# Local attention rewritten in 64x64 score blocks, with the query norm given to the exponential

## The chip, the core and the metric

The kernel runs on one core of a Trainium2 chip, and the metric is the time of one execution on the device in microseconds. A core has five engines that work side by side and hand data to each other by semaphores: TensorE (PE in the profile, its weight loads PEld), VectorE (DVE), ScalarE (ACT), GpSimd (POOL), and SyncE (SP), which here only issues DMAs. Each engine does its own instructions strictly in the order in which they are written.

## The reference, cut to what matters

The input is one sequence of 2048 tokens with 128 features. Two layers of local attention with a gated feed-forward part run first, then a causal multi-head attention over the whole sequence (called MLA below), then the same two layers again. The change is in the local attention, which is this:

```python
qkv = shift_token(x) @ wqkv                  # 8 heads of 64 for each of q, k, v
q = l2norm(q) * qs;  k = l2norm(k) * ksc
q, k = rotary_xpos(q, k)
# windows of 64 tokens: each window of queries sees its own keys and those of the window before
sim = jnp.einsum('bhwid,bhwjd->bhwij', bq * QK_SCALE, bk)
mask = (i < j) | (i > j + WINDOW) | (j == -1)
attn = jax.nn.softmax(jnp.where(mask, -big, sim), axis=-1)
out = jnp.einsum('bhwij,bhwjd->bhwid', attn, bv)
x = x + out @ wo
```

## The kernel before

The 2048 tokens are 16 tiles of 128 (T = 16), so a tile holds two windows of 64. There are four layers (L = 0, 1 before MLA, 2, 3 behind it), and each layer is a loop `attend(L, k)` over the tiles, followed by the feed-forward part in four groups of four tiles (`up`, `down`, `norm_T`, `shift_h`). Nothing schedules at run time: every engine has its own `attend`, written out by hand, in which tile k is at its scores and probabilities, tile k+1 at its key and value transposes and copies, and tile k+2 at its projection. What one call does on each engine is this:

- TensorE projects q and k (L1332) and v (L1322), transposes q (L1352) and k (L1366), computes scores for window w into bank 5+w (a mask product L1301 and four products of 128x128 over the pair of heads, L1305, on a query tile `qbd` that is half zeros), transposes the probabilities (L1342, L1358), multiplies by the values (L1374, L1382), and projects the output (L1314). L1396 transposes the x of the next tile.
- VectorE takes the row maxima (L1011, one for each window), scales q by its inverse norm (`scaled`, L993), inverts the sums (L1016, L1024), multiplies the probabilities by them (`normalised`, L999, twice), adds the projected output to x (L1020), does the rotary products (`rope`, L980 and L984, for q and for k), sums the squares for the norms (L1034), and copies k and half of the output out of PSUM (L1041, L1047).
- ScalarE computes eight exponentials of 128x128 (L748, each with a second instruction that reads the accumulated row sum), the squares of q and k (L755, L757), and the remaining copies out of PSUM (transposed probabilities L768 and L773, q L782 and L783, output L789, x L797 to L803, values three times L811 to L813).
- GpSimd adds the two rotary products (L567, L576), takes the power -1/2 of the norms (L572, L574) and scales k by its inverse norm (L582).

Every fp32 matrix product is two instructions in the trace. The functions that the diff touches follow with their line numbers.

## Time and profile before

| what | value |
|---|---|
| time before, median of 3 runs | 1359.63 us (1357.22 to 1363.37) |
| profiled execution | 1358.24 us, its span 1356.5 us, mean granted clock 0.951 |
| one tile of a steady attention loop | 9.84 us |
| first scores of layer 0, 1, 2, 3 | 33.28, 234.20, 958.16, 1159.59 us |
| first product of the feed-forward part of layer 0, 1, 2, 3 | 189.84, 391.22, 1115.23, 1316.65 us |

The span runs from the first to the last instruction of the core; the 1.7 us between it and the execution's own time lie around it. In rows of the timeline the first number is the start, the second how long the merged group of instructions lasted, and xN how many instructions it holds; the part in brackets is how long the engine sat idle before it and who released it. The distance between the starts of two groups on one engine says what a group costs there when nothing waits, since the recorded durations of neighbours overlap by some tens of nanoseconds.

### The profile page before, as it was taken

The page shows a single profiled execution, that of the slowest core. Times are in us where ns is not written, and L with a number is a line of the kernel's source. Part 1 is how long each engine was busy: PE and PEld are TensorE (multiplying, and loading weights), DVE is VectorE, ACT ScalarE, POOL GpSimd, SP SyncE. Part 2 cuts the span into 40 slices and gives each one's busy share as a digit, 9 for nine tenths or more (in the row PEclk, how much of TensorE's full clock was granted, in tenths as well). Part 3 has the DMA queues.
Part 4 walks back from the last instruction along what each step waited for, and adds up shares of the span by engine and source line. Part 5 has one row for each costly group of instructions (what it writes and reads, how often), then busy time and mean ns, then how long its engine had stood idle before and what let it go on. Part 6 is the DMA issues. An engine that isn't in the chain of part 4 may idle for free. (4 is left out here: it accounts for less than half of the span.)

```text
span 1356.5 us, 27499 instructions
## 1 busy us (share of the span) xinstructions
PE 1204.8 (89%) x9402; PEld 721.0 (53%) x9402; DVE 1152.2 (85%) x2249; ACT 994.3 (73%) x2717; POOL 652.9 (48%) x796
## 2 busy tenths in 40 slices
PE   3999998999996679898999999986899989899998
PEld 2667665676764354333333333321667666676765
DVE  7999987999977869689889999843899987999985
ACT  2889864999961555885878778884789883899972
POOL 4767644677634057321011332234767652777641
PEclk9999999999998768898999999996899999999999
DMA  7000000000000000000000100000000000000001
GB/s 227 1 2 2 1 1 1 1 2 1 1 1 5 1 2 2 1 2 1 1 2 1 64 2 2 2 2 1 1 1 1 2 1 1 1 1 1 2 2 31
DMA packets 12113, 12.90 MB, mean 10 GB/s; under 512 B 3133, under 2 KB 11175, under 8 KB 11719
## 3 DMA queue, kind: packets, MB, share of 16 engines
q1 hardware_dynamic: 11911, 11.02, 2.5%
q8 instruction: 76, 1.25, 0.4%
q14 instruction: 62, 0.51, 0.1%
q0 software_dynamic: 64, 0.13, 0.1%
HBM read 9.90 MB, written 1.05 MB: 8 GB/s over the span
## 5 line engine op out<-in xcount | busy, mean ns | idle before, releaser
L1247 DVE TENSOR_REDUCE arena<-banks 128x1 f32<-128x512 f32 (+3 forms) x640 | 344.0, 603 | 52.4 <-PE banks L1556 28.8
L918 ACT ACTIVATE arena<-banks 128x512 f32<-128x512 f32 (+3 forms) x640 | 294.1, 543 | 76.4 <-PE banks L1584 75.6
L574 POOL TENSOR_TENSOR arena<-arena,nhalf 128x16 f32<-128x16 f32 x64 | 187.4, 2928 | 5.3
L748 ACT ACTIVATE arena<-banks,arena 128x128 f32<-128x128 f32 x512 | 180.2, 378 | 12.2 <-DVE arena L1011 10.7
L1556 PE MATMUL banks<-arena 64*128 64x512 bf16 (+3 forms) x640 | 175.0, 371 | 11.3 <-DVE arena L1247 4.2
L1584 PE MATMUL banks<-arena 64*128 64x512 bf16 (+3 forms) x640 | 169.6, 363 | 17.2 <-DMA arena<-arena 9.4
L567 POOL TENSOR_TENSOR arena<-arena 128x512 f32<-128x512 f32 x64 | 82.0, 1281 | 190.7 <-DVE arena L984 190.7
L685 POOL TENSOR_SCALAR_AFFINE_SELECT arena<-arena 128x128 f32<-128x128 f32 x256 | 70.8, 294 | 210.2 <-ACT arena L918 206.3
L1600 PE MATMUL banks<-arena 128*16 128x512 f32 (+3 forms) x1280 | 152.6, 549 | 2.0 <-POOL arena L685 1.6
L1305 PEld LDWEIGHTS banks<-arena 128*128 128x128 f32 x1024 | 138.1, 195 | 4.8
L1305 PE MATMUL banks<-arena 128*128 128x128 f32 x1024 | 138.5, 278 | 0.0
L1332 PE MATMUL banks<-wqkv,arena 128*128 128x512 f32 x256 | 126.9, 620 | 4.0 <-DVE arena L984 2.3
L1584 PEld LDWEIGHTS banks<-arena 64*128 64x128 bf16 x640 | 47.2, 94 | 155.6 <-ACT arena L918 120.9
L999 DVE TENSOR_TENSOR arena<-arena 128x512 f32<-128x512 f32 x128 | 121.2, 947 | 2.3
L1011 DVE TENSOR_REDUCE arena<-banks 128x4 f32<-128x512 f32 x128 | 87.8, 691 | 29.6 <-PE banks L1305 28.7
L748 ACT ACTIVATION_READ_ACCUMULATOR arena<-banks,arena 128x1 f32 x512 | 110.3, 215 | 0.0
L993 DVE TENSOR_TENSOR arena<-arena 128x512 f32<-128x512 f32 x64 | 93.9, 1467 | 2.5 <-POOL arena L574 2.2
L980 DVE TENSOR_TENSOR arena<-banks,arena 128x512 f32<-128x512 f32 x128 | 87.4, 683 | 6.5 <-issue 4.3
L582 POOL TENSOR_TENSOR arena<-arena 128x512 f32<-128x512 f32 x64 | 86.5, 1351 | 5.0
L984 DVE TENSOR_TENSOR arena<-banks,arena 128x512 f32<-128x512 f32 x128 | 87.2, 681 | 0.0
L1332 PEld LDWEIGHTS banks<-wqkv,arena 128*128 128x128 f32 x256 | 50.3, 199 | 68.4 <-issue 66.1
L1556 PEld LDWEIGHTS banks<-arena 64*128 64x128 bf16 x640 | 53.6, 96 | 61.7 <-DVE arena L1247 29.5
(179 smaller groups left out, 2496.1 us busy)
## 6 DMA issues: line engine op xcount, KB each, us to landing
arena<-c_rot SPq DMA_DIRECT2D x1, 2048.0 KB, 8.6
wqkv<-L_ffn_wqkv SPq DMA_DIRECT2D x2, 768.0 KB, 6.8
arena<-c_rot SPq DMA_DIRECT2D x1, 1536.0 KB, 8.6
xm<-L_attn_x SPq DMA_DIRECT2D x2, 512.0 KB, 4.8
arena<-arena SPq DMA_DIRECT2D x64, 3.0 KB
out<-xm SPq DMA_DIRECT2D x4, 256.0 KB, 2.3
w<-L_ffn_w SPq DMA_DIRECT2D x2, 341.0 KB
arena<-c_rot SPq DMA_DIRECT2D x1, 512.0 KB, 5.6
```

The lines of the kernel that those rows point to most:

```text
L574: nc.gpsimd.tensor_tensor(rn[:, i % 2], ss[:, i % 2], nhalf[:, 0:16], ALU.pow).then_inc(s_qk_rnorm, 1)
L748: last = sc.activation(prob[:, w, p, :], psum[5 + w][:, p * P:(p + 1) * P], ACT.Exp, bias=nm[:, w, p:p + 1], accum_out=sm[:, w, p:p + 1])
L918: sc.activation(pb[:, n % 8, 0:w], psum[psB[n % 3]][:, 0:w], ACT.Exp).then_inc(s_b_exp, 1)
L993: ve.tensor_tensor(qk[:, 0:INNER].rearrange("p (h d) -> p h d", h=HEADS), ra[:, 0:INNER].rearrange("p (h d) -> p h d", h=HEADS), rn[:, t % ...
L999: ve.tensor_tensor(prob[:, w], prob[:, w], rs[:, w, :].unsqueeze(2).to_broadcast([P, PAIRS, P]), ALU.mult).then_inc(s_p_norm, 1)
L1011: ve.tensor_reduce(nm[:, w, :], psum[5 + w].rearrange("p (c k) -> p c k", c=PAIRS), AX.X, ALU.max, negate=True).then_inc(s_score_max, 1)
L1247: ve.tensor_reduce(mpart[:, 4 * CH[ch][0] + h, k, c:c + 1], psum[ring_bank[ev, n]][:, 0:w], AX.X, ALU.max).then_inc(s_a_max, 1)
L1305: last = te.matmul(psum[5 + w][:, p * P:(p + 1) * P], qbd[:, p, w, :], keys, start=False, stop=True, skip_group_check=True)
L1332: te.matmul(psum[c], hT[:, i % 2, 0:P], wqkv[:, L % DEPTH, c * INNER:(c + 1) * INNER], start=True, stop=True).then_inc(s_qk, 1)
L1556: ins = te.matmul(bank[:, 0:w], qst[c0][rows, k * P:(k + 1) * P], kst[c0][rows, 512 * c:512 * c + w], start=True, stop=not diag, skip_grou ...
L1584: last = te.matmul(psum[psB[n % 3]][:, 0:512 - lo], kst[c0][rows, j * P:(j + 1) * P], qst[c0][rows, 512 * q + lo:512 * (q + 1)], start=Tru ...
L1600: last = te.matmul(psum[BC][32 * h:32 * h + VW, lo:512], vv[:, j, 4 * g + h, :], pb[:, (4 * n + h) % 8, 0:512 - lo], start=j == 0, stop=j ...
```

## The change

The loop still runs over 16 tiles in four layers, but each engine's `attend(L, n)` is rewritten:

- Scores: head 2p+r now has its scores in bank 5+r, both windows in one bank (window w in partitions 64w to 64w+63). Each product takes 64 rows of the array (the half of r) and 64 columns (the half of w), 16 products of 64x64x128 for a tile in place of 8 of 128x128x128, on a plain transposed q (`qT`) in place of the half-empty `qbd`. Two mask products of 64 rows replace two of 128. Keys are kept in a ring of four tiles (`kT`) with a strip of the previous 64 keys ahead of it.
- Norms: q isn't scaled any more. The maximum of the raw scores is taken over both banks in one instruction (L1104), a small product with the inverse query norm gives the bias (L1107), and the exponential (L801) takes the inverse norm as its scale operand. q's two rotary products are added by GpSimd straight into the tile to be transposed.
- Sums: the probabilities aren't divided. The attended values come out with tokens in partitions (the transposed probabilities are now the stationary operand, L1509), are divided on VectorE on their way out of PSUM (L1117), transposed by TensorE (L1517, new) and copied by ScalarE (L832).
- Values: ScalarE copies them once (L816). The values of the window before are put in place by two DMAs for a tile, issued by SyncE (`previous_values`).
- Order and banks: q is squared and rotated ahead of k, and the shared banks are dealt out anew. The rotary tables of layers 1 and 3 are made by GpSimd, no longer by VectorE. The end of a layer's loop now overlaps with the first product of the feed-forward part: `up(L, 0, 0)` is issued in `attend(L, 16)`, ahead of the last tile's values and output projection.

The core of the diff (SyncE, GpSimd, ScalarE, VectorE, TensorE):

```diff
+                    K = T * L + t
+                    sp.wait_ge(s_v_ev, K + 1)
+                    if K > 1:
+                        sp.wait_ge(s_pv, K - 1)
+                    if t > 0:
+                        sp.dma_start(vm[0:64, t % 2], va[64:128, (t - 1) % 3]).then_inc(s_v_prev[t % 2], 16)
+                    sp.dma_start(vm[64:128, t % 2], va[0:64, t % 3]).then_inc(s_v_prev[t % 2], 16)
...
+                    pool.wait_ge(s_ssum, K + 2)
+                    nc.gpsimd.tensor_scalar(ss[:, (n + 1) % 4], ss[:, (n + 1) % 4], 1e-24, None, ALU.max).then_inc(s_ss_floor, 1)
+                    pool.wait_ge(s_ss_floor, K + 2)
+                    nc.gpsimd.tensor_tensor(rn[:, (n + 1) % 4], ss[:, (n + 1) % 4], nhalf[:, 0:16], ALU.pow).then_inc(s_qk_rnorm, 1)
+                    pool.wait_ge(s_k_sum, K + 2)
+                    pool.wait_ge(s_qk_rnorm, K + 2)
+                    if K >= 0:
+                        pool.wait_ge(s_k_T, K + 1)
+                    nc.gpsimd.tensor_tensor(qk[:, INNER:].rearrange("p (h d) -> p h d", h=HEADS), ra[:, INNER:].rearrange("p (h d) -> p h d", h=HEADS),
+                                            rn[:, (n + 1) % 4, HEADS:].unsqueeze(2).to_broadcast([P, HEADS, DH]), ALU.mult).then_inc(s_k_scaled, 1)
+                if 0 <= n + 2 < T:
+                    pool.wait_ge(s_q_rope, K + 3)
+                    if K + 2 > 0:
+                        pool.wait_ge(s_q_T, K + 2)
+                    nc.gpsimd.tensor_tensor(qk[:, 0:INNER], ra[:, 0:INNER], rb[:, 0:INNER], ALU.add).then_inc(s_q_sum, 1)
+                    pool.wait_ge(s_k_rope, K + 3)
+                    nc.gpsimd.tensor_tensor(ra[:, INNER:], ra[:, INNER:], rb[:, INNER:], ALU.add).then_inc(s_k_sum, 1)
...
-                if 0 <= k:
-                    for w in range(2):
-                        K2 = 2 * K + w
-                        act.wait_ge(s_score_max, K2 + 1)
-                        if K > 0:
-                            act.wait_ge(s_prob_T, K2 - 1)
-                        for p in range(PAIRS):
-                            last = sc.activation(prob[:, w, p, :], psum[5 + w][:, p * P:(p + 1) * P], ACT.Exp,
-                                                 bias=nm[:, w, p:p + 1], accum_out=sm[:, w, p:p + 1])
-                        last.then_inc(s_p_exp, 1)
...
+                for p in range(PAIRS):
+                    last = sc.activation(prob[:, r, p, :], psum[5 + r][:, p * P:(p + 1) * P], ACT.Exp, bias=nm[:, n % 2, r, p:p + 1],
+                                         scale=rn[:, n % 4, 2 * p + r:2 * p + r + 1], accum_out=sm[:, n % 2, r, p:p + 1])
+                return last
...
+                K = T * L + n
+                if 0 <= n - 2 < T:
+                    o_out(L, n - 2)
+                if 0 <= n - 1 < T:
+                    act.wait_ge(s_prob_T1, K)
+                    sc.copy(pT[:, 1].rearrange("p a b -> p (a b)"), psum[1]).then_inc(s_prob_Tev1, 1)
+                if 0 <= n + 1 < T:
+                    q_out(L, n + 1)
+                if 0 <= n + 2 < T:
+                    q_square(L, n + 2)
+                elif T <= n + 2 < T + 2:
+                    right_ev(L, n + 2 - T)
+                if 0 <= n < T:
+                    act.wait_ge(s_score_max, K + 1)
+                    exps(n, 0).then_inc(s_exp0, 1)
+                if 0 <= n + 2 < T:
+                    k_square(L, n + 2)
+                if 0 <= n < T:
+                    exps(n, 1).then_inc(s_exp1, 1)
+                if 0 <= n + 1 < T:
+                    v_out(L, n + 1)
+                elif T <= n + 1 < T + 2:
+                    norm_ev(L, n + 1 - T)
+                if 0 <= n < T:
+                    act.wait_ge(s_prob_T0, K + 1)
+                    sc.copy(pT[:, 0].rearrange("p a b -> p (a b)"), psum[0]).then_inc(s_prob_Tev0, 1)
+                if 0 <= n + 3 < T:
+                    h_out(L, n + 3)
...
-                if 0 <= k - 1:
-                    dve.wait_ge(s_proj, K)
-                    xt = xa[L % 2][:, k, :]
-                    ve.tensor_tensor(xt, psum[7][:, 0:DIM], xt, ALU.add).then_inc(s_attn_add, 1)
-                if 0 <= k < T:
-                    normalised(L, k, 0)
-                    dve.wait_ge(s_p_exp, 2 * K + 2)
-                    ve.reciprocal(rs[:, 1, :], sm[:, 1, :]).then_inc(s_p_recip, 1)
...
+                if 0 <= n - 1 < T:
+                    dve.wait_ge(s_exp1, K)
+                    ve.reciprocal(rs[:, (n - 1) % 2], sm[:, (n - 1) % 2]).then_inc(s_p_recip, 1)
+                if 0 <= n < T:
+                    dve.wait_ge(s_score, K + 1)
+                    ve.tensor_reduce(mx[:], banks[:, 5:7, :].rearrange("p r (c k) -> p r c k", c=PAIRS), AX.X, ALU.max, negate=True).then_inc(s_row_max, 1)
+                    dve.wait_ge(s_row_max, K + 1)
+                    dve.wait_ge(s_qk_rnorm, K + 1)
+                    ve.tensor_tensor(nm[:, n % 2], mx[:], rn[:, n % 4, 0:HEADS].rearrange("p (c r) -> p r c", r=2), ALU.mult).then_inc(s_score_max, 1)
+                if 0 <= n + 2 < T:
+                    q_rope(L, n + 2)
+                elif n + 2 == T:
+                    stats(L, 0)
+                elif n + 2 == T + 1:
+                    norm(L, 0)
+                if 0 <= n - 1 < T:
+                    dve.wait_ge(s_pv, K)
+                    dve.wait_ge(s_p_recip, K)
+                    ve.tensor_tensor(on[:].rearrange("p (c r d) -> p c r d", c=PAIRS, r=2), psum[3].rearrange("p (c r d) -> p c r d", c=PAIRS, r=2),
+                                     rs[:, (n - 1) % 2].rearrange("p r c -> p c r").unsqueeze(3).to_broadcast([P, PAIRS, 2, DH]), ALU.mult).then_inc(s_o_norm, 1)
+                if 0 <= n - 2 < T:
+                    add_out(L, n - 2)
+                if 0 <= n + 2 < T:
+                    k_rope(L, n + 2)
+                elif n + 2 == T + 1:
+                    stats(L, 1)
+                elif n + 2 == T + 2:
+                    norm(L, 1)
+                if 0 <= n + 1 < T:
+                    k_out(L, n + 1)
+                if 0 <= n + 2 < T:
+                    squares_sum(L, n + 2)
 
```

```diff
-                i = k + 2
-                K, Ki = T * L + k, T * L + i
-                if 0 <= k < T:
-                    pe.wait_ge(s_q_Tev, K + 1)
-                    pe.wait_ge(s_k_Tev, K + 1)
-                    if k == 0:
...
+            def scores(L, t):
+                K = T * L + t
+                pe.wait_ge(s_q_Tev, K + 1)
+                pe.wait_ge(s_k_Tev, K + 1)
+                if t == 0 and L % DEPTH:
...
+                halves = [slice(64 * r, 64 * r + 64) for r in range(2)]
+                for r in range(2):
+                    te.matmul(psum[5 + r], twice[halves[r], 0, :], wmask[halves[r], 0, :].unsqueeze(1).to_broadcast([64, PAIRS, P]),
+                              start=True, stop=False, skip_group_check=True)
+                if t == 0:
+                    for r in range(2):
+                        te.matmul(psum[5 + r], twice[halves[r], 1, :], wmask[halves[r], 1, :].unsqueeze(1).to_broadcast([64, PAIRS, P]),
+                                  start=False, stop=False, skip_group_check=True)
+                for p in range(PAIRS):
                     for w in range(2):
-                        if w and i < T:
-                            pe.wait_ge(s_h_T, Ki + 1)
-                        mask = wmask[:, 1 if w else (2 if k == 0 else 0), :].unsqueeze(1).to_broadcast([P, PAIRS, P])
-                        te.matmul(psum[5 + w], identb[:], mask, start=True, stop=False, skip_group_check=True)
...
-                        for p in range(PAIRS):
-                            flat = kring[:, p].rearrange("p h s q -> p (h s) q")
-                            keys = flat[:, u:u + 3:2, :] if w else (flat[:, 0:4:3, :] if u == 0 else flat[:, 1:3, :])
-                            last = te.matmul(psum[5 + w][:, p * P:(p + 1) * P], qbd[:, p, w, :], keys, start=False, stop=True, skip_group_check=True)
-                        last.then_inc(s_score, 1)
+                        for r in range(2):
+                            c = P * (t % KSLOT) + WIN * w
+                            last = te.matmul(psum[5 + r][halves[w], p * P:(p + 1) * P], qT[halves[r], t % 2, p, halves[w]], kT[halves[r], p, c:c + P],
+                                             start=False, stop=True, skip_group_check=True)
+                last.then_inc(s_score, 1)
...
+                for r in range(2):
+                    if r:
+                        pe.wait_ge(s_prob_Tev1, K + 1)
...
+                            h, rows = 2 * p + r, slice(64 * w, 64 * w + 64)
+                            v = va[:, t % 3] if w else vm[:, t % 2]
+                            last = te.matmul(psum[3][rows, h * DH:(h + 1) * DH], pT[:, r, p, rows], v[:, h * DH:(h + 1) * DH],
+                                             start=True, stop=True, skip_group_check=True)
+                last.then_inc(s_pv, 1)
```

TensorE in one steady tile of layer 0, before, from the first mask product to the first of the two value groups (L1382 and L1396 follow, and then the next tile's L1301):

```order
L1301 MATMUL banks<-masks,identb 128x512
L1305 MATMUL banks<-arena 128x128 x4
L1301 MATMUL banks<-masks,identb 128x512
L1305 MATMUL banks<-arena 128x128 x4
L1314 MATMUL banks<-wo,arena 128x128 x4
L1322 MATMUL banks<-wqkv,arena 128x512
L1332 MATMUL banks<-wqkv,arena 128x512 x2
L1342 MATMUL banks<-ident,arena 128x128 x4
L1352 MATMUL banks<-ident,arena 128x128 x4
L1358 MATMUL banks<-ident,arena 128x128 x4
L1366 MATMUL banks<-ident,arena 128x128 x4
L1374 MATMUL banks<-arena 64x64 x8
```

The same engine and place after the change, from the score products on (L1384, the two mask products, stands in front of them and comes next). L1414, L1423 and L1431 project q, k and v; L1509 are the values; L1530 the output projection; L1487 transposes probabilities, L1471 k, L1517 the attended values, L1447 x and L1458 q:

```order
L1394 MATMUL banks<-arena 64x128 x16
L1414 MATMUL banks<-wqkv,arena 128x512
L1423 MATMUL banks<-wqkv,arena 128x512
L1509 MATMUL banks<-arena 64x64 x16
L1530 MATMUL banks<-wo,arena 128x128 x4
L1431 MATMUL banks<-wqkv,arena 128x512
L1487 MATMUL banks<-ident,arena 128x128 x4
L1471 MATMUL banks<-ident,arena 128x128 x4
L1517 MATMUL banks<-ident,arena 128x128 x4
L1487 MATMUL banks<-ident,arena 128x128 x4
L1447 MATMUL banks<-ident,xa 128x128
L1458 MATMUL banks<-ident,arena 128x128 x4
```

The scores have shrunk from four groups to one, one transpose (L1517) is new, the transposes of probabilities come last but for x and q, and the q transpose of tile n+2 is the last thing ahead of the next tile's scores.

ScalarE in one steady tile of layer 0, before:

```order
L748 ACTIVATE arena<-banks,arena 128x128 x8
L755 ACTIVATE arena<-banks 128x512
L757 ACTIVATE arena<-banks 128x512
L768 COPY arena<-banks 128x512
L773 COPY arena<-banks 128x512
L782 COPY arena<-banks 64x8x64
L783 COPY arena<-banks 64x8x64
L789 COPY arena<-banks 128x4x64
L811 COPY arena<-banks 128x512
L812 COPY arena<-banks 64x512
L813 COPY arena<-banks 64x512
```

ScalarE in the same place after the change (L832 copies the output, L841 and L861 the probabilities, L808 q, L791 and L796 are the squares of q and k, L816 the values):

```order
L832 COPY arena<-banks 128x512
L841 COPY arena<-banks 128x512
L808 COPY arena<-banks 128x512
L791 ACTIVATE arena<-banks 128x512
L801 ACTIVATE arena<-banks,arena 128x128 x4
L796 ACTIVATE arena<-banks 128x512
L801 ACTIVATE arena<-banks,arena 128x128 x4
L816 COPY arena<-banks 128x512
L861 COPY arena<-banks 128x512
```

The eight exponentials are split by the square of k, and the copy of the values stands right behind them.

ScalarE at the end of layer 0 after the change, from the last tile's exponentials to the first gated product of the feed-forward part (L774 evicts the normalised input of a group, L871 is the Gelu with its table load):

```order
L801 ACTIVATE arena<-banks,arena 128x128 x8
L774 ACTIVATE arena<-banks,lb,lg 128x512
L861 COPY arena<-banks 128x512
L832 COPY arena<-banks 128x512
L841 COPY arena<-banks 128x512
L774 ACTIVATE arena<-banks,lb,lg 128x512
L871 ACT_TABLE_LOAD
L871 ACTIVATE arena<-banks,b 128x512
L832 COPY arena<-banks 128x512
```

TensorE at the same place (L1607 and L1610 are `up`, L1591 is `norm_T`; before the change all of the last tile's L1314 stood ahead of the first `up`):

```order
L1517 MATMUL banks<-ident,arena 128x128 x4
L1487 MATMUL banks<-ident,arena 128x128 x4
L1607 MATMUL banks<-arena,w 128x512
L1610 MATMUL banks<-arena,w 128x512
L1509 MATMUL banks<-arena 64x64 x16
L1530 MATMUL banks<-wo,arena 128x128 x4
L1591 MATMUL banks<-ident,arena 128x128 x4
L1517 MATMUL banks<-ident,arena 128x128 x4
L1530 MATMUL banks<-wo,arena 128x128 x4
L1607 MATMUL banks<-arena,w 128x512
L1610 MATMUL banks<-arena,w 128x512
```

The output projection of the last tile (L1530, second) waits for the copy L832 that ScalarE does behind the Gelu, and the second `up` stands behind it.

## Rows read from the trace of the kernel before

**Rows 1.** The page: busy time and share of the span of each engine

```profile
PE 1204.8 (89%) x9402; PEld 721.0 (53%) x9402; DVE 1152.2 (85%) x2249; ACT 994.3 (73%) x2717; POOL 652.9 (48%) x796
```

**Rows 2.** Timeline of one tile in layer 1: start, us, engine, line, operation

```profile
281.95 1.21 DVE L1034 TENSOR_REDUCE arena<-arena 128x16 f32<-128x1024 f32 x1
...
282.06 0.69 PE L1374 MATMUL banks<-arena 128*64 128x64 f32 x16
...
283.08 0.68 DVE L1041 COPY arena<-banks 128x512 f32<-128x512 f32 x1
...
283.14 0.33 PE L1396 MATMUL banks<-ident,xa 128*128 128x128 f32 x1
...
283.36 0.26 POOL L572 TENSOR_SCALAR arena<-arena 128x16 f32<-128x16 f32 x1
...
283.70 2.93 POOL L574 TENSOR_TENSOR arena<-arena,nhalf 128x16 f32<-128x16 f32 x1
...
283.91 0.38 PE L1301 MATMUL banks<-masks,identb 128*128 128x512 bf16 x1 [0.43 <-DVE arena L1041]
...
284.12 1.05 PE L1305 MATMUL banks<-arena 128*128 128x128 f32 x8
...
286.04 0.37 ACT L748 ACTIVATE arena<-banks,arena 128x128 f32<-128x128 f32 x1
286.12 1.05 PE L1314 MATMUL banks<-wo,arena 128*128 128x128 f32 x8
...
286.32 0.69 DVE L1011 TENSOR_REDUCE arena<-banks 128x4 f32<-128x512 f32 x1 [0.41 <-PE banks L1305]
...
286.93 1.48 DVE L993 TENSOR_TENSOR arena<-arena 128x512 f32<-128x512 f32 x1
...
287.01 1.02 PE L1322 MATMUL banks<-wqkv,arena 128*128 128x512 f32 x2
...
287.87 1.88 PE L1332 MATMUL banks<-wqkv,arena 128*128 128x512 f32 x4
...
287.94 1.37 POOL L582 TENSOR_TENSOR arena<-arena 128x512 f32<-128x512 f32 x1
...
288.93 0.60 ACT L755 ACTIVATE arena<-banks 128x512 f32<-128x512 f32 x1
...
290.41 0.60 PE L1352 MATMUL banks<-ident,arena 128*128 128x128 f32 x4
...
290.85 0.60 PE L1358 MATMUL banks<-ident,arena 128*128 128x128 f32 x4
...
291.79 1.21 DVE L1034 TENSOR_REDUCE arena<-arena 128x16 f32<-128x1024 f32 x1
```

**Rows 3.** Timeline of ScalarE at the end of layer 0's loop

```profile
185.15 0.81 ACT L726 ACTIVATE arena<-banks,lb,lg 128x512 f32<-128x512 f32 x1
185.82 0.41 ACT L735 COPY arena<-banks 128x256 f32<-128x256 f32 x1
```

**Rows 4.** Timeline in MLA: TensorE in four column groups, ScalarE without bias operand

```profile
701.00 1.05 PE L1600 MATMUL banks<-arena 128*16 128x512 f32 x8
...
702.40 2.06 ACT L918 ACTIVATE arena<-banks 128x512 f32<-128x512 f32 x4 [0.31 <-PE banks L1584]
```

**Rows 5.** Timeline around layers, and a window with granted clock (eighth figure from left)

```profile
213.69 1.02 PE L1429 MATMUL banks<-arena,w 128*128 128x512 f32 x2
...
234.20 0.50 PE L1301 MATMUL banks<-masks,identb 128*128 128x512 bf16 x1 [1.50 <-issue]
...
234.20:238.00 3.80, 3.80 (x18) 3.55 (x19) 1.78 (x3) 3.24 (x9) 3.80 (x2) 0.55 0.00 0
...
390.13 1.28 ACT L825 ACT_TABLE_LOAD   x1
...
391.22 1.02 PE L1429 MATMUL banks<-arena,w 128*128 128x512 f32 x2
...
393.38 1.02 PE L1429 MATMUL banks<-arena,w 128*128 128x512 f32 x2
```

More of the change, by code:

```diff
@@ L557, in layer @@
             def layer(L):
+                ahead = (L + 1) % DEPTH
                 if L % DEPTH == 0:
@@ L1628, in constants @@
     k = np.arange(P)[None, :]
-    even = np.where(k < WIN, k <= q, k >= q + WIN)
-    odd = (k >= q) & (k <= q + WIN)
-    first = (k < WIN) & (k <= q)
+    window = np.where(k < WIN, k >= q, k - WIN <= q)
+    own = k + 0 * q >= WIN
     BIG = np.float32(-1e30)
```

814 lines of the change are left out of this document (446 added, 368 removed).

## Prediction

> **What bounds the kernel now.** I read the page's busy times first. TensorE is at 89% and VectorE at 85% [rows 1], so neither gives way alone: a change of the period needs relief on both, or a shorter chain through both. Next comes the timeline of one steady tile [rows 2]. VectorE's L1034 starts at 281.95 and again at 291.79 us: a tile takes 9.84 us. The loop that closes in this time can be read off. The copy of k (L1041, 283.08) releases the first mask product at 283.91 (0.83 later; the bracket names L1041). From there it is 2.41 us to the second window's maximum, L1011 at 286.32, whose bracket names the scores L1305. VectorE then works without a gap until it comes to L1041 again at 292.92 (283.08 + 9.84): 6.60 us, with L993 as its longest piece, 1.48. 0.83 + 2.41 + 6.60 = 9.84. So VectorE's program plus the scores' latency is the bound.
>
> TensorE's own work in this tile is less. Scores of both windows take 283.91 to 286.12 = 2.21, of which a mask product is 0.21 (283.91 to 284.12) and a group of four products is then 2.21/2 - 0.21 = 0.89. L1314 takes 286.12 to 287.01 = 0.89, the projection of v 287.01 to 287.87 = 0.86, those of q and k twice that, 1.73. A group of four transposes takes 290.41 to 290.85 = 0.44, so four groups 1.76, and the single x transpose 0.11. The values take 282.06 to 283.14 = 1.08. Sum 8.64: 1.2 us a tile are idle, and TensorE is the next bound.
>
> **The change, engine by engine.** *VectorE* loses L993 (1.48) and the two normalisations, gains the division of the attended values (L1117, 512 elements out of PSUM, 0.68 as L1041), and takes one maximum over 1024 elements (1.21 by L1034) for two over 512 (0.69 each). The new L1107 is 8 elements; L1011 to L1034 gives 0.52 for 512 elements, so a fixed part of about 0.17, and I take 0.20. Together this is 3 us less and VectorE stops being a bound.
>
> *GpSimd* gets one more addition (1.37 as L582) a tile. Its chain from the end of the sums of squares is L572 to L574 0.34, the power 2.93, the scaling of k 1.37, and 0.2 for hand-overs: 4.85 in a tile of over 8. With two additions (2.7) its program is about 7.6 us, below TensorE's. The rotary tables go to it while it has nothing else in the feed-forward part; half of its span is idle [rows 1]. They cost nothing; without that cover they would delay a layer's first key by their few instructions, 1.4 us each.
>
> *TensorE.* The scores are 32 instructions of 128 columns. A group of four products is eight of them in 0.89, so 0.11 each, and if four blocks of the array run side by side they take 32 x 0.11 / 4 = 0.89. In MLA eight instructions of 512 columns on quarters of the array last 1.05 us [rows 4], hardly more than one full pair (1.02 for L1322, two instructions [rows 2]): blocks do run side by side. With the two masks also side by side (0.21) and about 0.1 for each turn into and out of the block shapes, the tile is 0.21 + 0.89 + 4 x 0.1 + 1.73 + 0.86 + 0.89 + 1.08 + five groups of transposes 2.20 + 0.11 = 8.37. I call it 8.3, since not every turn need cost. That is 1.1 less for the scores and 0.44 more for L1517.
>
> *ScalarE* copies less (the values once instead of three times), but each of its exponentials gets a second pointer operand, the scale. Now L748 to L755 is 286.04 to 288.93, 2.89 us for eight [rows 2], 0.36 each. What does a pointer cost? In MLA four exponentials of 512 without bias span 2.06; less the last one's 0.60 (L755) that is 0.49 from start to start [rows 4]. At the end of the layer an activation of the same size with both operands holds ScalarE from 185.15 to 185.82 = 0.67 [rows 3]. So two pointers cost 0.18, one 0.09, and eight exponentials 2.89 + 8 x 0.09 = 3.6. The lower bound is 2.89 (nothing), the upper 2.89 + 8 x 0.18 = 4.3. I take 3.6, as the rows have equal shapes. The Trainium skill, page "ScalarE: Activation LUTs", section "What ACT_TABLE_LOAD costs", says that each [128,1] pointer operand adds about 93 ns; by it the eight would take 0.74 more. The rows here agree at two pointers, and this speaks against the change, as the exponentials now stand on the path.
>
> *The new loop.* From the scores' start to the maximum: 0.21 + 0.89 + 0.1, and 0.2 of hand-over (2.41 - 2.21 before) = 1.40. Maximum 1.21, L1107 0.20, to ScalarE 0.14: 2.95. Eight exponentials 3.64 with k's square (0.60) in their midst: 4.24. ScalarE's copy of the values L816 (0.59, just under the 0.60 of L755) stands behind them, and the x transpose waits for it (both use bank 2): 0.72 with the hand-over. The x transpose (0.11), and behind it q's transpose (0.44) and a turn (0.09) stand ahead of the next scores. 2.95 + 4.24 + 0.72 + 0.64 = 8.55. TensorE alone gives 8.3, and both meet closely, so I take 8.6 for the tile: 1.24 less.
>
> The two DMAs for the previous window's values start after L816 and are needed at the values a tile later; SyncE has no other work in the loop, and I cost them at nothing. If they took more than some 8 us, each us over would stand on the loop.
>
> *End of a layer.* Before, from the first scores of layer 1 to the second `up` is 393.38 - 234.20 = 159.2 us [rows 5]. After: 14 tiles of 8.6 = 120.4; tile 14, with no projections of q and k behind it, 7.1; and the last tile. There, 2.95 + 3.64 + 0.15 = 6.7 to the end of the exponentials; L774 and L861 (0.67 as at 185.15 [rows 3], and 0.6), after which the first `up` (1.7) and the values (1.1) follow, to 11.1; L1517's input, the output projection, and the norm of group 1, to 13.7; then the copies L832, L841, L774, to 14.6; then, ahead of the last L832, the table load 1.28 [rows 5] and the Gelu 0.69: the last L832 ends at 17.7, the projection at 18.6. Sum 146.1: 13.1 less per layer, 52 over four. So of the 16 x 1.24 = 19.8 of the steady pitch, this end gives back some 7, mostly by idle TensorE time behind L832. Between `up(.,3,0)` and the scores of the next layer (213.69 to 234.20 = 20.5 [rows 5]) the start of the loop loses VectorE work; I take 19.0, so 1.5 twice = 3. The starts of layers 0 and 2 I leave alone (unknown; 0 to 2 each).
>
> *The clock.* The first scores of layer 1 come after a stretch with little TensorE work, and in 234.20 to 238.00 the granted clock is 0.55, near the lower of its two levels, 1.2 of 2.4 GHz; TensorE then takes up to twice as long [rows 5]. The new idle stretches at a layer's end (about 2 and 3 us) may do the same: at worst 1.7 us a layer; I put in 2 for all.
>
> **Sum**, against the profiled execution's 1358.24 (0.1% under the median of 1359.63): 1358.2 - 52 - 3 + 2 = 1305; on the median's scale 1306.
>
> **The rivals.**
> 1. *The second operand costs nothing.* For it: back-to-back activations overlap, and the two rows that price it are of another function and phase. The loop falls to 7.9 and TensorE decides: 8.3 a tile, 56 x 0.3 = 17 less, 1289.
> 2. *Hand-overs add up.* The loop crosses between engines six times, and 0.06 more each makes it 9.0: 56 x 0.4 = 22 more, 1328.
> 3. *Score blocks overlap only in pairs.* Then the scores take 1.8 in place of 0.9. The two rows of MLA are for column quarters with common rows, not for quadrants. The loop gets 0.9 more, 9.5 a tile, 56 x 0.9 = 50: 1355, no change.
> 4. *Slower: L1107 is held by GpSimd.* L993, VectorE's product of two SBUF tiles, takes 1.48 [rows 2], against 0.69 and 0.68 for 512 elements with one input out of PSUM. If such an instruction waits for a GpSimd one that is under way, L1107, the only one of this kind left and directly on the loop, waits up to the 1.37 of an addition each tile: 8.6 + 1.3 = 9.9, 56 x 1.3 = 73: 1378. Against it: at L1107, 2.6 us into the tile, I expect GpSimd in the power, which reads only 16 elements and need not hold anything (L1011 runs inside L574 in 0.69, though it has one input only). It decides from the point where the power ends before L1107 starts, or if the power holds it too. The Trainium skill, page "GPSIMD Engine Reference", section "Key points", says that GpSimd shares SBUF interfaces with VectorE instructions that have two SBUF inputs. L993's length fits it, but an inherent slowness of such products would too, and no row here parts them.
>
> The change could also fail to shorten anything because ScalarE becomes the bound by its whole program: two copies of probabilities, q, v and o (5 x 0.59), two squares (1.2), x (0.5), 3.64: 8.3. That is level with TensorE and inside the forecast.
>
> **How the numbers follow.** Forecast (8.4 to 8.75 a tile) 0.60, rival 1 0.20, rival 2 0.10, rival 3 0.05, rival 4 0.05. The low end, 1280, is rival 1 with better ends of layers (-9). The high end, 1337, is rival 2 with 9 more for the clock and the ends (MLA can enter its first products at another clock phase as well); outside are rivals 3 and 4 and tails, under 0.2. Half a per cent, 7 us, is about what a measurement of this kernel can tell from no change. Faster 0.90 (the first three and slivers are surely below 1353), same 0.05, slower 0.05.
>
> **What would show it.** The start-to-start time of L1394 in the steady tiles: 8.6, or 8.3 with TensorE gapless. L801: 0.45 from start to start; 0.36 is rival 1. The sixteen score products within 1.0 us of their first; 1.8 is rival 3. L1107 at 0.2 us; above 1 is rival 4. Idle time ahead of L1447 released by L816 in the forecast's loop. At the layer's end, idle time ahead of the last L1530, released by L832 behind the Gelu. The forecast is wrong at its root if VectorE or GpSimd has no idle time in the steady tile, or if L1509 waits for a DMA.

## The result, and the profile after

The changed kernel takes 1325.93 us (median of 4 runs, 1323.03 to 1326.7) against 1358.82 before; the ratio is 0.9746, with a 95% interval of 0.9725 to 0.9766. The forecast was 1306 with a range of 1280 to 1337: the sign and the range held, and the gain is 33 us where 53 were forecast. The profiled execution takes 1323.03 us, its span 1321.3; it is the fastest of the four, so traces are compared with 1323.0 and medians with 1325.9.

The page after, for [rows 1]:

```profile
PE 1181.3 (89%) x10690; PEld 683.2 (52%) x10690; DVE 973.7 (74%) x1945; ACT 908.6 (69%) x2461; POOL 657.9 (50%) x860
```

TensorE's share stays at 89% and VectorE's falls from 85% to 74%. The timeline of one steady tile of layer 1, from the scores to the next tile's scores, for [rows 2]:

```profile
270.16 1.10 PE L1394 MATMUL banks<-arena 64*64 64x128 f32 x32
...
271.19 1.13 PE L1414 MATMUL banks<-wqkv,arena 128*128 128x512 f32 x2
271.33 1.23 DVE L1104 TENSOR_REDUCE arena<-banks 128x8 f32<-128x1024 f32 x1 [0.88 <-PE banks L1394]
...
272.16 1.02 PE L1423 MATMUL banks<-wqkv,arena 128*128 128x512 f32 x2
...
272.59 0.17 DVE L1107 TENSOR_TENSOR arena<-arena 128x8 f32<-128x8 f32 x1
272.85 0.45 ACT L801 ACTIVATE arena<-banks,arena 128x128 f32<-128x128 f32 x1
...
273.11 1.15 PE L1509 MATMUL banks<-arena 128*64 128x64 f32 x32
...
273.29 0.46 ACT L801 ACTIVATE arena<-banks,arena 128x128 f32<-128x128 f32 x1
...
274.19 1.16 PE L1530 MATMUL banks<-wo,arena 128*128 128x128 f32 x8
...
275.19 1.02 PE L1431 MATMUL banks<-wqkv,arena 128*128 128x512 f32 x2
...
276.81 0.63 ACT L816 COPY arena<-banks 128x512 f32<-128x512 f32 x1
...
277.36 0.60 PE L1487 MATMUL banks<-ident,arena 128*128 128x128 f32 x4
...
277.79 0.27 PE L1447 MATMUL banks<-ident,xa 128*128 128x128 f32 x1
...
278.75 1.10 PE L1394 MATMUL banks<-arena 64*64 64x128 f32 x32
```

L1394 starts at 270.16 and again at 278.75: the tile takes 8.59 us, and the forecast had 8.6. No PE row here carries a wait for another engine; its groups follow each other without a gap. (The recorded durations of two such groups overlap by 0.16 us, more than the tens of nanoseconds said above: L1423 is recorded with 1.02 and holds the engine 0.86 where nothing slows it, so costs are read from start to start.) What stands between the starts is longer than forecast, though: 1.03 from L1394 to L1414 for score products worth about 0.9, then 0.97 to L1423 where 0.86 is a projection's own time, 0.95 from L1423 to L1509, 1.00 from L1530 to L1431 in place of 0.89. The x transpose L1447 starts at 277.79, 0.43 behind the transposes L1487, and not upon ScalarE's L816, whose copy is over at 277.44.

At the end of layer 0 the timeline of TensorE shows, from the last tile's scores on:

```profile
160.07 0.39 PE L1384 MATMUL banks<-masks 64*128 64x512 bf16 x2 [0.30 <-DVE arena L1087]
...
167.90 1.10 PE L1607 MATMUL banks<-arena,w 128*128 128x512 f32 x2 [0.53 <-ACT arena L774]
...
177.44 2.07 PE L1530 MATMUL banks<-wo,arena 128*128 128x128 f32 x8 [2.91 <-ACT arena L832]
179.30 1.91 PE L1607 MATMUL banks<-arena,w 128*128 128x512 f32 x2
181.01 1.91 PE L1610 MATMUL banks<-arena,w 128*128 128x512 f32 x2
```

and ScalarE in the same place:

```profile
174.93 1.28 ACT L871 ACT_TABLE_LOAD   x1
...
176.81 0.58 ACT L832 COPY arena<-banks 128x512 f32<-128x512 f32 x1
```

The table load stands ahead of the copy L832, with the Gelu between them, and TensorE waits 2.91 us for the copy, as the prediction said. The second `up` starts 19.2 us behind the last scores (forecast 18.6). What it did not say is seen in the durations: the projection takes 2.07 in place of 1.16 (the steady tile's), the two products of `up` 1.91 in place of 1.02. The windows of this stretch, with the granted clock in the eighth figure:

```profile
173.90:177.40 3.50, 0.63 (x6) 0.39 (x4) 0.39 (x1) 3.23 (x4) 0.00 (x0) 0.81 0.00 0
177.40:182.70 5.30, 5.26 (x12) 3.22 (x13) 0.65 (x2) 0.69 (x1) 0.00 (x0) 0.50 0.00 0
232.00:237.00 5.00, 4.94 (x44) 3.84 (x45) 1.64 (x4) 2.46 (x7) 4.32 (x4) 0.50 0.26 56
```

The clock falls in the idle stretch (1.00 until 175.90, 0.60 in the microsecond behind it, 0.50 from 176.90) and is then at its lower level, 1.2 of 2.4 GHz, for 5.3 us of nothing but work. All four layers' ends show this. The same is seen at the start of layer 1 (third window), where the timeline of TensorE reads:

```profile
223.25 0.39 PE L1384 MATMUL banks<-masks 64*128 64x512 bf16 x2 [0.83 <-ACT arena L808]
...
234.18 0.61 PE L1384 MATMUL banks<-masks 64*128 64x512 bf16 x2
234.71 1.99 PE L1394 MATMUL banks<-arena 64*64 64x128 f32 x32
...
244.06 0.39 PE L1384 MATMUL banks<-masks 64*128 64x512 bf16 x2
```

The first tile takes 10.93 us (223.25 to 234.18), the second 9.88 (234.18 to 244.06), of which the low clock holds 0.9 at L1394 alone (1.99 in place of 1.10).

### The profile page after: what moved, and what is told of

Its sections match the earlier page's. It is cut to its first block and busy times, and to the rows that moved or that the text cites. A ratio compares the mean times of both kernels' runs of the same rounds, so it can differ in the third digit from the quotient of the medians.

```text
span 1321.3 us, 29306 instructions
## 1 busy us (share of the span) xinstructions
PE 1181.3 (89%) x10690; PEld 683.2 (52%) x10690; DVE 973.7 (74%) x1945; ACT 908.6 (69%) x2461; POOL 657.9 (50%) x860
## 5 line engine op out<-in xcount | busy, mean ns | idle before, releaser
L801 ACT ACTIVATE arena<-banks,arena 128x128 f32<-128x128 f32 x512 | 228.5, 475 | 0.5
L1104 DVE TENSOR_REDUCE arena<-banks 128x8 f32<-128x1024 f32 x64 | 78.4, 1226 | 57.5 <-PE banks L1394 57.5
L801 ACT ACTIVATION_READ_ACCUMULATOR arena<-banks,arena 128x1 f32 x512 | 113.5, 222 | 0.0
L610 POOL TENSOR_TENSOR arena<-arena 128x512 f32<-128x512 f32 x64 | 81.8, 1278 | 48.2 <-DVE arena L1056 48.2
L608 POOL TENSOR_TENSOR arena<-arena 128x512 f32<-128x512 f32 x64 | 81.6, 1275 | 25.3 <-DVE arena L1056 25.3
L1487 PE MATMUL banks<-ident,arena 128*128 128x128 f32 x512 | 78.8, 277 | 14.5 <-ACT arena L801 14.5
L1509 PEld LDWEIGHTS banks<-arena 128*64 128x64 f32 x2048 | 64.9, 137 | 45.1 <-issue 45.1
L1530 PE MATMUL banks<-wo,arena 128*128 128x128 f32 x512 | 77.8, 297 | 11.6 <-ACT arena L832 11.6
L791 ACT ACTIVATE arena<-banks 128x512 f32<-128x512 f32 x64 | 38.3, 598 | 72.5 <-PE banks L1414 72.5
L1056 DVE TENSOR_TENSOR arena<-banks,arena 128x512 f32<-128x512 f32 x128 | 87.4, 682 | 0.0
L1487 PEld LDWEIGHTS banks<-ident,arena 128*128 128x128 f32 x512 | 61.1, 142 | 50.5 <-issue 27.5
L1183 DVE SCALAR_TENSOR_TENSOR arena<-banks,b,arena 128x512 f32<-128x512 f32 x48 | 36.1, 752 | 63.5 <-PE banks L1621 21.8
```

The lines of the kernel that those rows point to most:

```text
L610: nc.gpsimd.tensor_tensor(ra[:, INNER:], ra[:, INNER:], rb[:, INNER:], ALU.add).then_inc(s_k_sum, 1)
L801: last = sc.activation(prob[:, r, p, :], psum[5 + r][:, p * P:(p + 1) * P], ACT.Exp, bias=nm[:, n % 2, r, p:p + 1], scale=rn[:, n % 4, 2 * ...
L1056: return ve.tensor_tensor(o2, other, ts, ALU.mult)
L1487: last = te.transpose(psum[r][:, p * P:(p + 1) * P], prob[:, r, p, :], ident[:])
L1530: last = te.matmul(psum[1][:, 0:DIM], oT[:, t % 2, p, :], wo[:, L % DEPTH, p, :], start=p == 0, stop=p == PAIRS - 1)
```

## The experiments

All start from the kernel after the change.

**What bounds the steady tile.** Three kernels: a constant as scale of the exponentials; half an output projection; both.

```diff
-                                         scale=rn[:, n % 4, 2 * p + r:2 * p + r + 1], accum_out=...
+                                         scale=0.03, accum_out=...
```
```diff
-                for p in range(PAIRS):
-                    last = te.matmul(psum[1][:, 0:DIM], ..., start=p == 0, stop=p == PAIRS - 1)
+                for p in range(2):
+                    last = te.matmul(psum[1][:, 0:DIM], ..., start=p == 0, stop=p == 1)
```

> The exponentials take the constant 0.03 as scale in place of the inverse query norm (the output is another one). Both theories expect one pointer operand less to shorten L801 from about 0.435 to 0.36 us from start to start. Theory A, TensorE's own program is the bound of the steady tile: it stays at 8.59 us, the time at about 1321 to 1326. Theory B, the forecast's loop through scores, maximum, eight exponentials, copy of the values and x transpose: the tile falls by about 0.3 to 8.3, and the time by about 17 us.

> The output projection takes two of its four products of a tile (half of the attended values is left out of the sum), which is 0.44 us less for TensorE and nothing less for ScalarE or VectorE. Theory A (TensorE's program is the bound): the tile falls to about 8.15, or to where the loop of theory B binds. Theory B (the loop through the exponentials): the tile stays at 8.55 to 8.6, as the projection stands beside the exponentials.

> Both edits, a constant scale and half an output projection. Theory A: as with half a projection alone if no other loop is near, 8.15. Theory B: as with the constant scale alone, 8.3, or TensorE's 8.15. If either edit alone leaves the tile at 8.59 and both lower it, the two bounds are level, and each alone hides the other.

They took 1315.05, 1309.80 and 1287.63 us (one run each; the kernel before took 1359.99 beside them). With the constant scale, ScalarE's and TensorE's timelines show

```profile
270.14 0.36 ACT L801 ACTIVATE arena<-banks,arena 128x128 f32<-128x128 f32 x1
...
270.49 0.37 ACT L801 ACTIVATE arena<-banks,arena 128x128 f32<-128x128 f32 x1
```

```profile
284.32 0.39 PE L1384 MATMUL banks<-masks 64*128 64x512 bf16 x2
...
292.92 0.39 PE L1384 MATMUL banks<-masks 64*128 64x512 bf16 x2
```

so an exponential comes every 0.35 us (0.44 after the change), and the tile is 8.60 as before: the second operand costs 0.09 and is hidden. With half a projection, and then with both edits, TensorE's timelines show

```profile
275.51 0.39 PE L1384 MATMUL banks<-masks 64*128 64x512 bf16 x2
...
283.87 0.39 PE L1384 MATMUL banks<-masks 64*128 64x512 bf16 x2
...
291.04 0.42 PEld L1487 LDWEIGHTS banks<-ident,arena 128*128 128x128 f32 x4 [0.18 <-ACT arena L801]
```

```profile
283.81 0.39 PE L1384 MATMUL banks<-masks 64*128 64x512 bf16 x2
...
291.96 0.39 PE L1384 MATMUL banks<-masks 64*128 64x512 bf16 x2
```

that is 8.36 and 8.15. Taking 0.44 from TensorE gives only 0.24, and all of it once the exponentials are shorter. So TensorE's program is 8.59, the loop through the exponentials 8.36, and theory A holds. With half a projection the wait that the loop makes stands at the second transposes of probabilities: their weight load L1487 is released by the exponentials L801, and not L1447 by L816. This loop does not bind in the steady tile of the kernel as it is; it does in the second tile of a layer, which has no output projection yet: 8.35 us in layers 0 and 2, and 7.70 with the constant scale. From there comes most of the 11 us that the constant scale gains (8.0 between the two profiled executions): in its trace the first two tiles of the four layers are 6.4 us shorter together, and at the end of each layer the first `up` starts 7.1 us behind the last scores, not 7.8.

**What the score blocks cost.** The sixteen products twice, and in another order:

```diff
+                for _ in range(2):
                     for p in range(PAIRS):
                         for w in range(2):
                             for r in range(2):
```
```diff
-                for p in range(PAIRS):
-                    for w in range(2):
-                        for r in range(2):
+                for r in range(2):
+                    for w in range(2):
+                        for p in range(PAIRS):
```

> Every score product is issued twice (the scores come out doubled ahead of the mask). What the 32 more instructions add to a tile is what the score products cost: 0.9 us if four 64x64 blocks run side by side as forecast (tile 9.45), 1.8 if only two do (10.3), 3.5 if none.

> The sixteen score products of a tile in another order: both windows and all pairs of one half of the rows first, then the other half, where before neighbours took turns between the halves. If neighbours of the same rows can't run side by side with each other, only blocks of two different column halves can, and they come four apart: the score products take 1.7 us or more in place of 0.9, a tile 9.4 or more. If any order overlaps, the tile stays at 8.59.

The first took 1384.35 us, the second 1434.18 (one run each). Their timelines, L1384 in the first, the scores and what follows them in the second:

```profile
281.04 0.39 PE L1384 MATMUL banks<-masks 64*128 64x512 bf16 x2
...
290.51 0.39 PE L1384 MATMUL banks<-masks 64*128 64x512 bf16 x2
```

```profile
285.55 2.56 PE L1394 MATMUL banks<-arena 64*64 64x128 f32 x32
288.04 1.12 PE L1414 MATMUL banks<-wqkv,arena 128*128 128x512 f32 x2
```

Doubled products make the tile 9.47, 0.88 more: 32 more instructions cost a quarter of the 0.11 each that the prediction read for one alone, so they run four abreast, and rival 3 is refuted. In the other order the same 32 instructions take 2.49 us (285.55 to 288.04) in place of 1.03 and the tile is 10.05 (up to 10.45 elsewhere in this trace). In the order of the change, neighbours in the program use different rows of the array and write different banks; in the other order four products in a row use the same block and the same bank. Which of these makes the difference this run does not part. The gain of the small blocks hangs on the order of three loops, and in the wrong one this change is slower than the kernel before (1434.18 against 1361.00 beside it).

**Turns between shapes.** The values right behind the scores:

```diff
                 if 0 <= n < T:
                     scores(L, n)
+                if 0 <= n - 1 < T - 2:
+                    values(L, n - 1)
                 if 0 <= n + 2 < T:
                     project_q(L, n + 2)
...
-                if 0 <= n - 1 < T:
+                if T - 2 <= n - 1 < T:
                     values(L, n - 1)
```

> The value products stand right behind the scores, ahead of the projections of q and k, and the squares of q and k each one place later on ScalarE, so that TensorE turns once less into and out of its block shapes (three stretches of other shapes become two). If a turn costs 0.1 to 0.25 us of TensorE's time, as the rows after the change suggest (L1414 follows L1394 by 1.03, L1423 follows L1414 by 0.97 where 0.86 is the product's own), the tile falls to 8.3 to 8.4, where the loop through the exponentials binds (8.35). Rival: the projection of q is 1.1 us later for VectorE and GpSimd, whose chain to q's transpose then sets the tile, 8.7 to 9.5.

1383.79 us (one run), the rival's way and beyond its 8.7 to 9.5 for the tile. TensorE's timeline:

```profile
292.92 1.02 PE L1423 MATMUL banks<-wqkv,arena 128*128 128x512 f32 x2
293.78 1.05 PE L1530 MATMUL banks<-wo,arena 128*128 128x128 f32 x8
294.67 1.02 PE L1431 MATMUL banks<-wqkv,arena 128*128 128x512 f32 x2
296.36 0.63 PE L1487 MATMUL banks<-ident,arena 128*128 128x128 f32 x4 [0.67 <-DVE arena L1056]
```

L1423 to L1530 is 0.86 now and L1530 to L1431 0.89, each 0.1 less than from L1423 and L1530 to what followed them before: a turn does cost 0.1, twice. But L1487 now waits 0.67 for VectorE's rotary product L1056, which had to wait for q, and the scores wait for the copy of k: the tile is 9.63, and 9.96 every fourth time. The order that the change chose pays the turns and hides the chain.

**The end of a layer.** Three kernels, timed in 4 runs each. Fill the idle stretch with thrown-away work; move ScalarE's copy; reorder the whole end.

```diff
+                if n == T:
+                    pe.wait_ge(s_exp1, T * (L + 1))
+                    for _ in range(3):
+                        te.matmul(psum[5], w1[:, L % DEPTH, 0:P], hnT[:, 0], start=True, stop=True)
```
```diff
+                o_out(L, T - 1)
                 gelu(L, 0, 0)
-                o_out(L, T - 1)
```
```diff
 ScalarE
                 gelu(L, 0, 0)
+                norm_ev(L, 1)
                 o_out(L, T - 1)
 TensorE (VectorE's norm(L, 1) likewise goes ahead of L1117)
                     up(L, 0, 0)
+                    norm_T(L, 1)
...
-                project_o(L, T - 1)
...
                     up(L, g, 1)
+                    if g == 0:
+                        project_o(L, T - 1)
```

> Three products of 128x512 (2.6 us of TensorE work, thrown away) are put in the idle 2.9 us ahead of the last output projection of each layer; no other instruction moves. Theory A, the idle stretch lets the clock fall, and that costs 0.9 at L1530, 0.85 each at the next L1607 and L1610: the granted clock stays at full speed there, the time is 4 x 2.6 = 10 us less. Rival, the clock falls whatever TensorE does there, or for what it did earlier: no change in the time, or up to 1 us a layer more.

> ScalarE copies the last tile's output (L832) ahead of the first Gelu and its table load, one instruction moved and nothing else. Theory A (idle time and what it does to the clock): the wait ahead of the last L1530 falls from 2.9 to about 1.1, the granted clock stays higher, and the time is between 4 x 1.8 = 7 (the clock falls all the same) and 4 x 4.4 = 18 us less. Rival (the Gelu is late then, and what waits for it takes the gain back): the third up product starts as late as now, and the time is less by under 3 us.

> At the end of a layer the norm of group 1 goes ahead of the division of the last tile but one on VectorE, its transpose goes right behind the first up product on TensorE, the second up product ahead of the last output projection, and ScalarE evicts the norm behind the Gelu. Theory A: TensorE has no long wait left from the last scores on; the second up starts about 12.5 us behind the last tile's scores in place of 19.2, the third about 17 in place of 23.6, and the time is 4 x 6 to 7.5 = 24 to 30 us less, about 1298. Rival (the Gelu and the products of its gate, not the output projection, set the pace of this stretch): under 3 us a layer, above 1312.

| kernel | median us | ratio to before, 95% |
|---|---|---|
| after | 1325.93 | 0.9746 (0.9725 to 0.9766) |
| end filled | 1313.88 | 0.9658 (0.9625 to 0.9691) |
| copy first | 1306.29 | 0.9602 (0.9576 to 0.9629) |
| end reordered | 1295.85 | 0.9525 (0.9486 to 0.9564) |

With the end filled, TensorE's timeline and the same window as above:

```profile
177.44 1.16 PE L1530 MATMUL banks<-wo,arena 128*128 128x128 f32 x8 [0.33 <-ACT arena L832]
```

```profile
177.40:182.70 5.30, 5.26 (x20) 3.27 (x21) 2.39 (x9) 1.68 (x3) 0.00 (x0) 1.00 0.00 0
```

L1530 still starts at 177.44, since nothing was moved, and it takes 1.16 at a granted clock of 1.00. 12 us are gained by giving TensorE useless work, against 10 expected (9.1 between the two profiled executions): the low clock came from the idle stretch, and the rival (it falls anyway) is refuted. With the copy first the wait is the 0.9 that is left, and at the end of layer 0 the clock stays up:

```profile
175.63 1.16 PE L1530 MATMUL banks<-wo,arena 128*128 128x128 f32 x8 [0.91 <-ACT arena L832]
```

20 us less, a little above the 7 to 18 expected. The Gelu, which is now later, delays nothing: the third `up` starts 18.95 us behind the last scores in place of 23.62. The clock stays up in three of the four layers only. At the end of layer 3 the same wait of 0.91, at 1265.53, is followed by an L1530 of 1.58 and an L1607 of 1.91, so even this wait, 2 us behind one of 1.41, is not safe. With the whole end reordered (VectorE's norm now goes ahead of the division of the last tile, not of the last but one as the expectation has it) the last scores and the second `up` are

```profile
160.56 0.39 PE L1385 MATMUL banks<-masks 64*128 64x512 bf16 x2 [0.30 <-DVE arena L1088]
...
173.37 1.02 PE L1609 MATMUL banks<-arena,w 128*128 128x512 f32 x2
```

12.8 us apart in place of 19.2, and 30 us are gained, the upper end of the 24 to 30 expected.

**The start of layers 1 and 3.**

```diff
+                if n == 0 and L % DEPTH:
+                    filler(L, 2)          # two products of 128x512 into bank 3; filler(L, 1) behind transpose_k
                 if 0 <= n < T:
                     transpose_p(L, n, 0)
```

> At the first tile of layers 1 and 3, three thrown-away products of 128x512 fill the idle 2.15 and 1.08 us before and behind the first two transposes. Theory A (the idle time lets the clock fall, and the slow products of the second tile come from it): the second tile falls from 9.9 to about 8.4, the first stays at 10.9 or falls by 0.7, and the time is 3 to 4 us less. Rival (the pipeline's filling, not the clock, makes these two tiles long): no change within 1 us.

1318.94 us (4 runs), ratio 0.9698 (0.9672 to 0.9725). The interval just touches that of the kernel after. In its trace the second tile is 8.35 in both layers, as expected, but in layer 1 the low clock now lies in the first tile:

```profile
224.89 0.39 PE L1384 MATMUL banks<-masks 64*128 64x512 bf16 x2 [0.83 <-ACT arena L808]
...
225.56 1.98 PE L1394 MATMUL banks<-arena 64*64 64x128 f32 x32
...
236.46 0.39 PE L1384 MATMUL banks<-masks 64*128 64x512 bf16 x2
```

(11.57 us in place of 10.93). Over both layers the first two tiles are 3.4 us shorter; that the median fell by 7 is more than these tiles explain, and between the two profiled executions it is 1.6. With the copy first, layer 1 had its second tile at 8.35 without any filler, while layer 3 had 10.93 and 9.84. And a start moves where nothing was edited: the first two tiles of layer 0 take 8.57 + 8.35 in the trace after the change and 9.51 + 9.05 in this one, where the second L1487 (1.11) and the scores behind it (1.45) are slow. So where the clock is low at a start hangs on more than the idle time in it, and what the filler is worth is not settled.

**Both, as the best version.**

> The reordered end of the layer together with the three thrown-away products at the first tile of layers 1 and 3. If the two gains are of different places and add up: 30 us for the end and 6 to 7 for the start, about 1290. If the start only gained because the clock had been low shortly before (the slow end of the layer), the fill adds nothing to the reordered end, 1296, or costs up to 1 us.

The reordered end together with the filler takes 1289.35 us (6 runs, 1287.33 to 1296.13), ratio 0.9500 (0.9475 to 0.9525): 36.6 us below the kernel after. The interval overlaps that of the reordered end alone, so the end's 30 us are shown and the filler's share on top of it isn't.

**A product of two SBUF tiles beside GpSimd** (rival 4's mechanism). Two thrown-away products of this kind on VectorE:

```diff
+                if a:
+                    link(ve.tensor_tensor(ra[:, INNER:2 * INNER], wqkv[:, 0, 0:INNER], wqkv[:, 0, INNER:2 * INNER], ALU.mult))
+                else:
+                    link(ve.tensor_tensor(ra[:, 0:INNER], wqkv[:, 0, 0:INNER], wqkv[:, 0, INNER:2 * INNER], ALU.mult))
```

> VectorE gets two thrown-away products of 128x512 with both inputs in SBUF: one ahead of q's rotary products, while GpSimd is in its power (L596), one ahead of k's, while GpSimd is in its addition (L608). Rival 4 of the prediction says that such an instruction is held while GpSimd reads large tiles: the second lasts 1.0 us or more (up to 1.9), as L993 did before with 1.48, and the first 0.7 if the power doesn't hold it. If products of two SBUF tiles are slow by themselves, both last the same 1.4 to 1.5. If neither holds, both last 0.7.

1385.78 us (one run). VectorE's rows are the two products (L1055 ahead of q's rotary products, L1053 ahead of k's), GpSimd's what it did meanwhile:

```profile
287.09 0.69 DVE L1055 TENSOR_TENSOR arena<-wqkv 128x512 f32<-128x512 f32 x1 [0.28 <-ACT arena L791]
...
289.82 1.35 DVE L1053 TENSOR_TENSOR arena<-wqkv 128x512 f32<-128x512 f32 x1
```

```profile
285.29 2.93 POOL L596 TENSOR_TENSOR arena<-arena,nhalf 128x16 f32<-128x16 f32 x1
...
289.35 1.27 POOL L608 TENSOR_TENSOR arena<-arena 128x512 f32<-128x512 f32 x1
```

Beside the power the product takes 0.69, beside the addition 1.35, ending 0.55 behind GpSimd's end at 290.62 (medians of the 64 of each: 0.695 and 1.352). So VectorE is held by GpSimd's large operation and not by the power. The trace of the kernel before shows the same without any edit, in the two products of one tile that divide the probabilities (L999, equal in shape):

```profile
288.60 1.26 DVE L999 TENSOR_TENSOR arena<-arena 128x512 f32<-128x512 f32 x1
...
289.98 0.69 DVE L999 TENSOR_TENSOR arena<-arena 128x512 f32<-128x512 f32 x1
```

The first runs beside GpSimd's scaling of k (L582, 287.94 to 289.31), the second behind it, with GpSimd idle. L993's 1.48 [rows 2] likewise lies beside two large operations of GpSimd (its addition L576 from 286.59 on, then L582), and the first L993 of the kernel, at 29.36 with GpSimd idle, takes 0.69. The rule on shared interfaces in the Trainium skill, page "GPSIMD Engine Reference", section "Key points", fits the addition; the power, with 16 elements read, held nothing here. L1107 takes 0.17 after the change, where GpSimd is in that power; an L1107 beside an addition was not tried.

## Why the prediction was right, and where 20 us went

- **The steady tile, 8.6:** right in number (8.59), with its two bounds interchanged: TensorE is gapless, and no idle time stands ahead of L1447. The step "TensorE alone gives 8.3" was 0.3 too low: it allowed 0.1 for four turns and then rounded down, while the groups show 0.6 beyond the bare products (8.59 against 7.97), and a product behind a block shape is itself 0.1 longer. The step "8.55" for the loop through the exponentials was 0.2 too high (8.36, second experiment): it ran through L816 and L1447, where the second L1487 is what waits for the exponentials. One error was down and the other up, and the larger of the two bounds came out the same; that the number is right to 0.01 is luck. The operand costs its 0.09, as forecast, and is hidden, so rival 1's condition made no difference to the tile.
- **Scores four abreast, the masks, VectorE out of the bound, GpSimd hidden, L1107 at 0.2:** all as forecast (0.88 for the products, VectorE idle 0.9 ahead of L1104, 0.17). No L1509 waits for a DMA. Two readings behind rival 4 were wrong: L1011 does not run inside the power, which ends at 286.63 while L1011 ends at 287.01 [rows 2], and the two L999 shown above did part "held by GpSimd" from "slow by itself" before the change.
- **End of a layer to the second `up`:** 19.2 against 18.6 forecast, and the wait behind the Gelu is there as said. The prediction's way from 14.6 to 17.7 holds a table load of 1.28, a Gelu of 0.69 and a copy of 0.59, which make 2.56 and not 3.1; the copy ended at 17.3. Without the low clock, 0.86 at L1530, the stretch would be 18.4.
- **The clock, "2 for all":** this is the term that was mis-sized. At each end L1530 holds TensorE 0.86 longer (1.86 to the next group, where L1530 holds it 1.00 in the steady tile), and L1607 and L1610 0.85 each (1.71 against 0.86), 2.6 a layer, 10.4 in all, above even the 1.7 a layer that the prediction called the worst; the fill takes 12 off. And the start of layers 1 and 3, where the prediction had no term for the clock, takes 10.93 + 9.88 for two tiles where layer 0 takes 3.9 less, 7.8 for two layers. The rows of the two layers part this: from the first scores to the second L1487 layer 1 takes 8.81 (223.25 to 232.06) and layer 0 7.39 (32.54 to 39.93), which is 1.4 more waiting (2.15 ahead of the first L1487 against 0.73); from there to the second tile's L1423, at 238.03 and 43.42, it takes 5.97 against 3.49, which is 2.5 of low clock; behind that both are equal. So the clock cost 10.4 + 5.0 = 15.4, where 2 were put in.
- **"1.5 twice = 3" between layers:** mis-sized in the small. From `up(.,3,0)` to the next layer's first scores 20.34 us pass (202.91 to 223.25) in place of 20.51: 0.3 for both places in place of 3.

10.4 - 2 + 7.8 + 2.7 = 18.9, against 18.0 between the forecast 1305 and the profiled execution's 1323.0. Small terms of both signs, about -1 together, make up the rest: tile 14 took 7.60 in place of 7.1, the first 14 tiles of layer 0 took 119.93 in place of 120.4, and the first scores of layer 0 came 0.7 earlier than before.

## What to carry to other kernels

Count an idle stretch of TensorE twice: for its length, and for the slow products behind it; here each wait of 2.9 us cost 2.6 more behind it, so a forecast that has such a wait in every layer should carry the slow clock as a term for every layer, not once. When a loop is overlapped with the next part, look at which engine's queue the last tile's small copies stand in: one copy behind a table load and a Gelu cost 20 us here, over four layers. And when products are cut into blocks of the array, the order of the issuing loops is part of the change.

## What the runs showed of the hardware

- Sixteen fp32 products of 64x64x128 took 1.03 us with the row half and the column half changing fastest, and 2.49 us with the pairs changing fastest.
- A change of the block shape cost about 0.1 us of TensorE's time, once on the way in and again on the first products behind it.
- A [128,1] scale operand cost an exponential 0.09 us (0.44 against 0.35 from start to start).
- VectorE's product of two SBUF tiles took 0.69 us during GpSimd's power of 16 elements or with GpSimd idle, and 1.26 to 1.48 us beside its operations of 512.
- 2.6 us of thrown-away products in an idle stretch of 2.9 us kept the granted clock at 1.00 where it had been 0.50. A wait of 0.91 us in the same place left it up in three layers, and in the fourth slow products followed.
